# Output rows dealt to partitions in fours, identity added on GpSimd, matrix 0 transposed by TensorE

**Trace summary.** The page is one execution under the profiler, slowest core; times in us unless marked ns, Lnnn a source line. Parts: engine busy times, 40 slices in busy tenths (PEclk is TensorE's granted clock), DMA queues, the critical chain, the costliest instruction groups (busy, mean ns, idle before and its releaser), DMA issues.

```text
span 204.8 us, 2792 instructions
## 1 busy us (share of the span) xinstructions
PE 189.5 (93%) x796; PEld 150.1 (73%) x796; DVE 166.5 (81%) x224; ACT 100.8 (49%) x160; POOL 0.7 (0%) x6
## 2 busy tenths in 40 slices
PE   7559968999899999999999999999999999999993
PEld 6346836878688787878787787878787887878782
DVE  0249398998989898998989898989989898989910
ACT  3202173635637374636547274736456373746361
POOL 1000000000000000000000000000000000000000
PEclk9757979999999999999999999999999999999999
DMA  3999983999989899999989999999999898942346
GB/s 111 248 284 171 279 130 89 276 276 290 295 272 248 298 226 298 269 269 301 295 263 259 303 232 315 246 268 299 286 284 294 276 246 309 234 188 94 111 183 226
DMA packets 44372, 50.38 MB, mean 246 GB/s; under 512 B 1616, under 2 KB 33872, under 8 KB 42448
## 3 DMA queue, kind: packets, MB, share of 16 engines
q1 hardware_dynamic: 44224, 49.81, 90.6%
q10 hardware_dynamic: 144, 0.52, 0.8%
HBM read 33.55 MB, written 16.78 MB: 246 GB/s over the span
## 4 chain that ended last, share of the span: by engine, by line
DVE 44%; issue 22%; ACT 16%; SPq 6%; DMA 6%; PE 4%; ACTq 1%; DVEq 1%
DVE Tt_sb L294 23%; DVE x_lo L313 11%; DVE Tt_sb L307 8%; ACT x_hi L244 7%; DMA T_sb<-in_L_cond_T_dram 6%; ACT Tt_hi L249 5%; PE acc_ps L192 4%; ACT y_sb L254 4%; SPq L134 3%; DVE Tt_lo L320 2%; SPq L167 1%; SPq L143 1%; DVEq L354 0%; ACTq L282 0%; ACTq L248 0%
## 5 line engine op out<-in xcount | busy, mean ns | idle before, releaser
L192 PE MATMUL acc_ps<-x_lo,Tt_hi 128*128 128x512 f32 x256 | 97.8, 403 | 3.8 <-DVE x_lo L313 3.8
L192 PE MATMUL acc_ps<-x_hi,Tt_hi 128*128 128x512 f32 x256 | 96.9, 400 | 2.3 <-ACT x_hi L244 1.9
L249 ACT CAST Tt_hi<-Tt_sb 128x512 fp32r<-128x512 f32 x63 | 39.2, 622 | 92.2 <-DVE Tt_sb L307 92.2
L192 PE MATMUL acc_ps<-x_hi,Tt_lo 128*128 128x512 f32 x256 | 72.6, 396 | 2.8 <-DVE Tt_lo L320 2.8
L294 DVE STREAM_TRANSPOSE Tt_sb<-T_sb 128x512 f32<-128x512 f32 x63 | 68.5, 1088 | 5.1 <-DMA T_sb<-in_L_cond_T_dram 4.8
L192 PEld LDWEIGHTS acc_ps<-x_lo,Tt_hi 128*128 128x128 f32 x256 | 47.7, 191 | 19.8 <-DVE x_lo L313 10.6
L192 PEld LDWEIGHTS acc_ps<-x_hi,Tt_lo 128*128 128x128 f32 x256 | 49.0, 192 | 13.9 <-DVE Tt_lo L320 3.5
L192 PEld LDWEIGHTS acc_ps<-x_hi,Tt_hi 128*128 128x128 f32 x256 | 48.7, 191 | 13.9 <-ACT x_hi L244 2.6
L320 DVE TENSOR_TENSOR Tt_lo<-Tt_sb,Tt_hi 128x512 fp32r<-128x512 f32 x63 | 41.5, 660 | 10.4 <-ACT Tt_hi L249 10.3
L313 DVE TENSOR_TENSOR x_lo<-x_sb,x_hi 128x1024 fp32r<-128x1024 f32 x32 | 39.2, 1225 | 2.3
L254 ACT COPY y_sb<-acc_ps 128x512 f32<-128x512 f32 x64 | 36.8, 581 | 3.8 <-PE acc_ps L192 3.8
(11 more groups left out here) (6 smaller groups left out, 0.9 us busy)
## 6 DMA issues: line engine op xcount, KB each, us to landing
x_sb<-in_x_dram SPq DMA_DIRECT2D x15, 1024.0 KB, 5.6
T_sb<-in_L_cond_T_dram SPq DMA_DIRECT2D x60, 256.0 KB, 6.7
out_dram<-y_sb SPq DMA_DIRECT2D x15, 1024.0 KB, 6.8
out_dram<-y_sb SPq DMA_DIRECT2D x4, 256.0 KB, 3.7
T_sb<-in_L_cond_T_dram SPq DMA_DIRECT2D x4, 192.0 KB, 5.7
x_sb<-in_x_dram ACTq DMA_DIRECT2D x1, 512.0 KB, 3.8
x_sb<-in_x_dram SPq DMA_DIRECT2D x1, 512.0 KB, 6.7
T_rows<-in_L_cond_T_dram SPq DMA_DIRECT2D x1, 256.0 KB, 2.6
```

Of the source, the lines that this page charges most:

```text
L192: return nc.tensor.matmul(acc_ps[s][r][:], T_part[s][:, r, c], x_part[s][:, c], start=first, stop=last)
L249: nc.scalar.copy(Tt_hi[s][:, r], Tt_sb[:, r] if from_sb else Tt0_ps).then_inc(Tt_hi_ready, 1)
```

**Old kernel.**

| | before |
|---|---|
| time, median of 3 runs (lowest to highest) | 203.05 us (202.55 to 205.07) |
| span of the profiled execution | 204.8 us |
| TensorE matmuls busy | 189.5 us (93%), 796 instructions |
| VectorE busy | 166.5 us (81%), 224 instructions |
| ScalarE busy | 100.8 us (49%), 160 instructions |
| GpSimd busy | 0.7 us |
| bytes moved, mean rate | 50.38 MB, 246 GB/s |
| packets; under 2 KB, under 8 KB | 44372; 33872, 42448 |
| chain that ended last | DVE 44%, issue 22%, ACT 16%, DMA queue 6%, DMA 6%, PE 4% |

**Task.**

```python
def reference(x, itok, T):          # x (16, 512, 512), itok (16,), T (100, 512, 512), all fp32
    Tb = T[itok - 1]
    return x + jnp.einsum('bij,bjk->bik', Tb, x)
```

**Patch.** Output row 4m+r, not row 128r+m, now stands on partition m of row group r. A partition's four output rows are then contiguous in memory, and a store has pieces of 8 KB instead of 2 KB. The columns of T are dealt to match: row groups are taken with a stride of four in T_sb, and VectorE's transposes write with a stride of four elements. The identity is added by GpSimd, once per matrix, to T_sb in place, through a mask built at the start, ahead of VectorE's transposes; VectorE no longer adds it. All four row groups of matrix 0 are loaded as rows and transposed by TensorE into PSUM, and the transposes of group r+1 stand among the products of group r. At the start the load of matrix 1 is issued ahead of that of x 1, and the load of matrix 2 waits for nothing but x.

```diff
     x_rows = x.rearrange("b (p c) k -> b p c k", c=C)
-    T_cols = T.rearrange("t (h a) (g n) -> t g a h n", a=BLK, g=G)
-    out_rows = out.rearrange("b (r m) k -> b m r k", m=P)
+    T_cols = T.rearrange("t (a s) (g n) -> t g a s n", a=BLK, g=G)
+    T_rows = T.rearrange("t (m r) j -> t m r j", r=C)
+    out_rows = out.rearrange("b (m r) k -> b m r k", r=C)
     def lanes(g):
         return slice(g * BLK, (g + 1) * BLK)
...
             return ctx.enter_context(nc.semaphore(name))
         identity = sb("identity", [P, P], F32)
+        diagonal_mask = sb("diagonal_mask", [P, P], F32)
         x_sb = [sb(f"x_sb{s}", [P, C, D], F32) for s in range(SLOTS)]
         T_sb = [sb(f"T_sb{s}", [P, D // BLK, C * BLK], F32) for s in range(SLOTS)]
...
                   for s in range(SLOTS)]
-        T0_rows = sb("T0_rows", [P, D], F32)
-        Tt0_ps = acc_ps[1][0][:].rearrange("p (c m) -> p c m", c=C)
+        T0_rows = sb("T0_rows", [P, C, D], F32)
+        Tt0_ps = [acc_ps[1][r][:].rearrange("p (c m) -> p c m", c=C) for r in range(C)]
         MOVED, T_MOVED = 16, 16 * G
...
         T_loaded = [sem(f"T_loaded{s}") for s in range(SLOTS)]
         y_stored = [sem(f"y_stored{s}") for s in range(SLOTS)]
-        T0_loaded = sem("T0_loaded")
+        T0_loaded = [sem(f"T0_loaded{r}") for r in range(C)]
         T0_ready = sem("T0_ready")
         x0_begun = sem("x0_begun")
         zeroed = sem("zeroed")
         identity_ready = sem("identity_ready")
-        transposed = sem("transposed")
+        mask_built = sem("mask_built")
+        T_ready = sem("T_ready")
         Tt_ready = sem("Tt_ready")
         x_hi_ready = sem("x_hi_ready")
         x_lo_ready = sem("x_lo_ready")
...
         multiplied = sem("multiplied")
         y_ready = sem("y_ready")
+        def own_diagonal(s):
+            whole = T_sb[s][:]
+            partitions, (slot, _), column = whole.ap
+            return bass.AP(tensor=whole.tensor, offset=whole.offset,
+                           ap=[partitions, [D // BLK * column[0], P * BLK // D], [slot + column[0], D // BLK]])
         def load_x0(engine, half, loaded):
             engine.dma_start(x_sb[0][:, halves(half)], x_rows[0, :, halves(half)]).then_inc(loaded, 16)
...
             pool.wait_ge(zeroed, 1)
             nc.gpsimd.affine_select(out=identity[:], in_=identity[:], compare_op=ALU.not_equal, fill=1.0,
                                     base=0, pattern=[[-1, P]], channel_multiplier=1).then_inc(identity_ready, 1)
+            nc.gpsimd.memset(diagonal_mask[:], 0.0).then_inc(mask_built, 1)
+            pool.wait_ge(identity_ready, 1)
+            for r in range(C):
+                pool.wait_ge(T0_loaded[r], MOVED)
+                own = T0_rows[:, r, r::C]
+                nc.gpsimd.tensor_tensor(own, own, identity[:], ALU.add).then_inc(T0_ready, 1)
+                if r == 0:
+                    for g in range(G):
+                        pool.wait_ge(mask_built, g + 1)
+                        nc.gpsimd.affine_select(out=diagonal_mask[:], in_=diagonal_mask[:], compare_op=ALU.not_equal,
+                                                fill=1.0, base=-g * (BLK + P * BLK // D),
+                                                pattern=[[-1, P * BLK // D], [0, D // BLK]],
+                                                channel_multiplier=1).then_inc(mask_built, 1)
+            pool.wait_ge(mask_built, G + 1)
+            def add_identity(s, loads):
+                pool.wait_ge(T_loaded[s], T_MOVED * loads)
+                mask = diagonal_mask[:].rearrange("p (a s) -> p a s", s=D // BLK)
+                nc.gpsimd.tensor_tensor(own_diagonal(s), own_diagonal(s), mask, ALU.add).then_inc(T_ready, 1)
+            with pool.Fori(0, TURNS) as turn:
+                for s in range(SLOTS):
+                    add_identity(1 - s, turn + 1)
+            add_identity(1, TURNS + 1)
         @block.sync
         def _(sp):
...
                 sp.dma_start(out_rows[bass.ds(b, 1)].rearrange("o m r k -> (o m) r k"), y_sb[s][:]
                              ).then_inc(y_stored[s], 16)
-            def reload(b, s):
+            def reload(b, s, used_before=True):
                 t = picked(b)
                 sp.wait_ge(x_lo_ready, (b - 1) * HALVES)
                 load_x(b, s)
-                sp.wait_ge(transposed, (b - 1) * C - 1)
+                if used_before:
+                    sp.wait_ge(Tt_ready, (b - 1) * C)
                 load_T(t, s)
             t = picked(0)
-            sp.dma_start(T0_rows[:], T[t, 0:P].rearrange("o m j -> (o m) j")).then_inc(T0_loaded, 16)
-            load_x0(sp, 1, x_loaded[0])
-            for g in range(G):
-                sp.dma_start(T_sb[0][lanes(g), C:], T_cols[t, g, :, C:].rearrange("o a h n -> (o a) h n")
-                             ).then_inc(T_loaded[0], 16)
+            for r in range(C):
+                sp.dma_start(T0_rows[:, r], T_rows[t, :, r].rearrange("o m j -> (o m) j")
+                             ).then_inc(T0_loaded[r], 16)
+                if r == 0:
+                    load_x0(sp, 1, x_loaded[0])
+            load_T(picked(1), 1)
             load_x(1, 1)
-            load_T(picked(1), 1)
-            reload(2, 0)
+            reload(2, 0, used_before=False)
             with sp.Fori(0, RELOAD_TURNS) as turn:
                 for s in range(SLOTS):
                     b = turn * SLOTS + s
...
                 return nc.tensor.matmul(acc_ps[s][r][:], T_part[s][:, r, c], x_part[s][:, c], start=first, stop=last)
             def stage(b, s):
                 for r in range(C):
                     pe.wait_ge(Tt_hi_ready, b * C + r + 1)
                     if r == 0:
...
                             last = product(s, r, c, Tt_lo, x_hi, last=(c == C - 1))
                     last.then_inc(multiplied, 1)
+            def transpose_T0(r):
+                pe.wait_ge(T0_ready, r + 1)
+                for c in range(C):
+                    last = nc.tensor.transpose(Tt0_ps[r][:, c], T0_rows[:, r, c::C], identity[:])
+                last.then_inc(Tt_ready, 1)
+            def first_stage():
+                for half in range(HALVES):
+                    cs = range(half * HC, (half + 1) * HC)
+                    if half == 0:
+                        pe.wait_ge(Tt_hi_ready, 1)
+                    pe.wait_ge(x_hi_ready, half + 1)
+                    for c in cs:
+                        product(0, 0, c, Tt_hi, x_hi, first=(c == 0))
+                    if half == 1:
+                        transpose_T0(1)
+                    pe.wait_ge(Tt_lo_ready, 1)
+                    for c in cs:
+                        product(0, 0, c, Tt_lo, x_hi)
+                    pe.wait_ge(x_lo_ready, half + 1)
+                    for c in cs:
+                        last = product(0, 0, c, Tt_hi, x_lo, last=(c == C - 1))
+                last.then_inc(multiplied, 1)
+                for r in range(1, C):
+                    pe.wait_ge(Tt_hi_ready, r + 1)
+                    for c in range(C):
+                        product(0, r, c, Tt_hi, x_hi, first=(c == 0))
+                        product(0, r, c, Tt_hi, x_lo)
+                    if r + 1 < C:
+                        transpose_T0(r + 1)
+                    pe.wait_ge(Tt_lo_ready, r + 1)
+                    for c in range(C):
+                        last = product(0, r, c, Tt_lo, x_hi, last=(c == C - 1))
+                    last.then_inc(multiplied, 1)
             def warm_up(products):
                 for _ in range(products):
                     nc.tensor.matmul(acc_ps[1][C - 1][:, 0:P], identity[:], identity[:], start=True, stop=True)
...
             warm_up(WARM_UP)
-            pe.wait_ge(T0_ready, 1)
-            for c in range(C):
-                last = nc.tensor.transpose(Tt0_ps[:, c], T0_rows[:, c::C], identity[:])
-            last.then_inc(Tt_ready, 1)
+            transpose_T0(0)
             warm_up(KEEP_WARM)
-            with pe.Fori(0, TURNS + 1) as turn:
+            first_stage()
+            stage(1, 1)
+            with pe.Fori(1, TURNS + 1) as turn:
                 for s in range(SLOTS):
                     stage(turn * SLOTS + s, s)
...
             def round_T(b, s, r, from_sb=True):
                 act.wait_ge(Tt_ready, b * C + r + 1)
-                nc.scalar.copy(Tt_hi[s][:, r], Tt_sb[:, r] if from_sb else Tt0_ps).then_inc(Tt_hi_ready, 1)
+                nc.scalar.copy(Tt_hi[s][:, r], Tt_sb[:, r] if from_sb else Tt0_ps[r]).then_inc(Tt_hi_ready, 1)
             def take(b, s, r):
...
             load_x0(act, 0, x0_begun)
             act.wait_ge(x0_begun, MOVED)
             round_x(0, 0)
-            round_T(0, 0, 0, from_sb=False)
-            for r in range(1, C):
-                round_T(0, 0, r)
+            for r in range(C):
+                round_T(0, 0, r, from_sb=False)
             round_T(1, 1, 0)
             for s in range(SLOTS):
                 stage(s, s, 1 + s, None, True)
...
         def _(dve):
             def transpose(s, r):
```

(35 more changed lines are left out.)

**Outcome.** The edit saved 3.8% of the run time.

| | before | after |
|---|---|---|
| time, median (lowest to highest) | 202.80 us (202.16 to 205.07) | 195.50 us (195.32 to 195.94) |
| ratio, 95% interval | | 0.9624 (0.9576 to 0.9672) |

The change makes the kernel faster by 7.3 us. The profiled execution of after has a span of 193.4 us (its own time 195.32 us). Of before, the execution whose rows stand above, with 204.8 us, was a long one: its matrix 1 came late.

A forecast was written before the change was run, and what follows sets the result against it. VectorE's full loop held TensorE back; relieved, TensorE should become the limit. From 203.05 us, less 9.6 us in the steady stretch, plus 1 us lost at the start, it forecast 194.5 us, range 191 to 200.

The forecast's parts named there:

- a small excess of VectorE's loop: Steady loop: TensorE waits for x because VectorE's loop is full; 0.65 us of relief per matrix needed.
- four additions that leave VectorE: VectorE's loop: four additions of 0.38 us per matrix go, with drain and ScalarE wait; 1.5 us per matrix.
- 0.09 us more for a strided addition: VectorE's additions: 0.38 us strided against 0.293 us contiguous, 0.09 us more per 128; used to judge the transposes.
- The size of the steady gain: Products of matrices 1 to 15: 161.1 us in place of 170.7, at most 9.6 us to be had.
- The start: Twelve more TensorE transposes cost 3 x 0.75 us but replace waits; net 1 us lost.
- the stores off the path: Output stores: 8 KB pieces lighten the queue and are not on the path; no time counted.
- Transposes, GpSimd and the stores in the loop: Steady loop: VectorE's transposes stay at 1.09 us, GpSimd's addition is hidden, 8 KB stores are off the path.
- the rival that would have ended at 217 us: VectorE's transposes: strided write raises each from 1.09 to about 1.7 us, ending near 217 us; slower had chance 0.07.

The follow-up runs named there:

- second profile: The kernel before, run once more unchanged to get another profile; 202.38 us, span 200.6 us.

**Why the prediction was right, and where its terms were off.**

The forecast was 194.5 us (191 to 200) and faster; 195.50 us was measured, against 202.80 us before. Figures of the kernel before are below from its second profile (span 200.6 us), unless the first (204.8 us) is named.

**The main cause** is VectorE's loop, which was just too long for TensorE. Before, it took 11.39 us per matrix where TensorE's 48 products need 10.88 us, so TensorE lost about 0.5 us to a wait for x_lo in every matrix. After the change the products follow one another without a stop, 0.2267 us apart instead of 0.2373, and the chain that ended last is TensorE for 90%. Leaving the additions out of the kernel before, with its old stores and start, gave 195.29 us (193.14 to 196.38), as fast as the change (195.50), and its products came 0.2267 us apart too. That the prediction saw: a small excess of VectorE's loop (it put it at 0.65 us per matrix), taken away by a larger relief, after which TensorE is the limit.

**That the relief comes from GpSimd was assumed, and is not needed.** The prediction priced the gain as four additions that leave VectorE, each with a drain and a wait for ScalarE. The rows that it cites show no such wait: before the 63 additions VectorE stood idle for 2.0 us in all. What the loop has is one wait of 0.69 us per round, for ScalarE's cast of the last row group. With the four additions put back on VectorE, as contiguous blocks of 128x128 that the new row order makes possible, the kernel still took 195.44 us; with the same four in the old form (32 partitions, steps of four elements) it took 203.82 us against 203.40 us for the kernel before beside it. So the new row order carries the gain as well as the move does, by the form of the addition: 292 ns against 379, and a round of VectorE's loop of 10.80 us against 11.40. The prediction read this price in the rows (0.09 us more for a strided addition) and used it only to judge the transposes. No run separates the steps, the 32 partitions and the broadcast identity; what the trace says of them stands in the last section. The Trainium skill, page "SBUF — State Buffer", section "Door 1: The DMA port swizzle", says that accesses that step to a new 16-byte line each time pay a penalty; fp32 in steps of four elements does just that, and the 379 ns against 292 for as many elements per partition agree with it, without showing that the steps are the cause.

**The size of the steady gain** was put at 9.6 us, from 0.241 to 0.2275 us per product over 708 products; from the first product of matrix 1 to the first of the last row group of matrix 15, the kernel before took 170.6 us and the one after 162.2 us, 8.4 us less. The pace was right (0.2267), but the forecast took every product at that pace, and the first row group of matrix 1 still waits for the splitting of x 1: 4.47 us for 12 products, 1.75 us more than at the pace.

**The start** was forecast to lose 1 us, by twelve more transposes on TensorE (0.75 us for each four) against waits that they replace. It lost 0.7 us: TensorE began matrix 1 at 24.64 us, and at 23.92 us in the second profile of before. This figure is loose, and near the forecast in part by luck: in the five profiles with the new start matrix 1 begins between 24.36 and 25.68 us. Four transposes took 0.39 us of TensorE's time, from the first to the next product; but the first product of matrix 0 came at 9.9 to 10.6 us in the profiles with the new start and at 8.0 to 8.8 us in the three with the old one, which the prediction did not have. In the profile that the prediction had, the first one, matrix 1 began at 28.07 us: its T landed some 4 us later in that execution than in the second, and TensorE ended matrix 0 some 2.7 us later. The second profile had no such late matrix to repair. The order of the first loads is worth nothing: with x first again the time was 195.40 us.

**The end,** from the start of TensorE's last four products, grew from 200.6 - 196.37 = 4.2 us to 193.4 - 188.69 = 4.7 us. The prediction put the stores off the path, and the last one is on it: with the stores alone put back to pieces of 2 KB the end was 4.2 us again, and the wait for the last store 1.7 us in place of 2.2 us. The sum is 8.4 - 0.7 - 0.5 = 7.2 us, as the spans (200.6 and 193.4 us) show.

**Transposes, GpSimd and the stores in the loop** went as forecast. With the strided write a transpose took 1120 ns in place of 1088, not 1.7 us, the rival that would have ended at 217 us. That 1.7 us came from no row: the 0.09 us per 128 elements that the prediction read would make it about 1.45 us (an estimate: 1.09 + 4 x 0.09), and four saved additions of 0.38 us just pay for that. GpSimd's addition (572 ns) let VectorE wait 11.7 us in all, off the path. The Trainium skill, page "GPSIMD Engine Reference", section "Engine selection", says that GpSimd takes about twice VectorE's time for elementwise work on two inputs. The trace is in line with it, with 572 ns against 292 for a 128x128 addition, but is no clean test: GpSimd's addition steps through T_sb, VectorE's was contiguous. Stores put back to pieces of 2 KB left the time at 195.14 us.

**What to carry to other kernels.**

When two engines run side by side in a loop, compare one round of each: here 11.39 against 10.88 us, so that any relief over 0.5 us gives the same gain there, and no second relief of VectorE can add to it. Before moving an operation to another engine, ask whether the layout can make it cheaper where it is; a diagonal that falls on a contiguous block was enough here. Judge the start of a kernel by two profiles, for matrix 1 began 4 us later in one execution of the kernel before than in another.

**What the runs showed of the hardware that was not expected.**

VectorE's price for a small operation is more than its own duration. The addition in strided form on 32 partitions took 0.09 us longer than the contiguous one on 128, but VectorE's round with four of them took 0.60 us longer (11.40 against 10.80 us), and 0.91 us longer without the 0.31 us for which the shorter round waits for ScalarE's x_hi. The instructions beside it start later too (0.51 against 0.19 us from the start of the addition to that of the next instruction).

Where these late starts stand is regular; the figures are means of the rounds from 40 to 180 us. A contiguous addition behind a subtraction starts 0.09 us before that one has ended. In the strided form the additions of row groups 1 to 3, on partitions from 32, 64 and 96 on, start 0.03 us after it has ended, and the instruction behind those of groups 1 and 2 starts only 0.13 and 0.03 us after their end. The addition of row group 0, with the same steps but on partitions from 0 on, lets the next instruction start 0.08 us before its own end, as the contiguous one does. So the late starts go with the partition at which the addition begins and not with its steps; no run changed that alone, so the cause is not shown.

The same step of four elements, added to the write of a transpose that already read in such steps, cost only 32 ns in 1.1 us.
